# Two of eight shared feed-forward chunks computed at the end of attention, with the shared weights split there

## The chip, the cores and the metric

One core of one Trainium2 chip. The metric is the device time of one execution of the whole layer in microseconds (us), as the median of several runs. The engines are TensorE (PE), VectorE (DVE), ScalarE (ACT), GpSimd (POOL) and SyncE (SP, which here only issues transfers). Each engine works through its own list of instructions in order; semaphores connect the lists.

## What is computed

```python
x = L0_attn_hidden_states                              # 4 x 1024 tokens, 512 wide
x = x + _layernorm(_L0_attn_ref(_layernorm(x), Wq, bq, Wk, bk, Wv, bv, Wo))
x = x + _layernorm(_L0_ffn_ref(_layernorm(x), gate_w, bias_corr, up_w, down_w,
                               shared_up_w, shared_down_w))
...
# _L0_ffn_ref: 32 experts of width 256, each token goes to 4, at most 256 tokens per expert
h = relu2(jnp.einsum('ecd,ehd->ech', xe, up_w))
ye = jnp.einsum('ech,edh->ecd', h, down_w)
gathered = jnp.where(valid[:, None], ye[e_flat, pos], 0.0) * topk_w
routed = gathered.reshape(T, K, D).sum(axis=1)
shared = relu2(hidden_states @ shared_up_w.T) @ shared_down_w.T   # width 1024, every token
return routed + shared
```

The attention is linear (keys and queries go through elu + 1), 16 query heads over 4 key heads. relu2 is the square of the relu. The routing picks 4 of 8 groups and then 4 of 32 experts by scores, and numbers the tokens of each expert.

## The kernel before

The 4096 tokens are 32 tiles of 128 rows, in 8 chunks of 4 tiles. Every product is made of three matmuls (`three`, L64): each operand is split into a high part, rounded for the fast path of PE, and a low part, the difference. So ACT copies the high part of an operand and DVE or POOL subtracts to get the low part. Three phases follow each other, each a block of its own with a barrier behind it.

**Attention** (`phase_attention`, L84). After eight preparatory steps `walk` (L193) goes over ten chunks c, four head groups g and four tiles t; each engine has its own `slot(c, g, t)`, which names its work of this step. Chunks 0 to 7 hold query, state and output matmuls; the work behind the output of chunk c is done one chunk later (residual, two layer norms, the turned rows, the logits) or two (placement, slots, weights, scatter of the rows to the experts), so that chunks 8 and 9 hold only these. ACT copies the output from PSUM (L575), DVE takes statistics (L813), POOL the reciprocal root (L468, L472), DVE scales (L830, L836), PE turns the rows (L1121), ACT keeps them (L584), SP writes them to `x2` (L358), PE makes logits (L1128), DVE chooses experts (L851), PE numbers tokens (L1138), DVE computes slots and weights (L921, L933), and POOL scatters rows to `slots` by 16 indirect transfers a chunk (L439). SP's list holds loads of query weights (`load_wq`, L260) and of state products (L287, L295), each behind waits.

**Experts** (`phase_experts`, L1262). 32 experts, loads one expert ahead.

**Shared and combine** (`phase_shared`, L1453). The shared weights are loaded in four pieces of two column blocks each and split in chunk 0. `walk` (L1496) runs chunks 0 and 1, a loop over 2 to 6, and chunk 7; in a chunk there are eight steps f, one for each 128 hidden units. In step f PE makes `up(c, f)` (12 matmuls of 128x512) and the `down` of two steps earlier (12 more); ACT does relu, square and the copy of the high part (L1647), DVE the low part (`hid_low`, L1702). In odd steps DVE sums the four gathered expert rows of one tile with their weights (`add_rows`, L1715); in step 1 it adds the four shared results of the chunk before (`close`, L1730). In even steps one tile of the chunk before is finished: statistics on DVE (L1739), reciprocal root on POOL (`deviation`, L1604), scaling and residual on DVE (`finish`, L1752), store by SP. POOL gathers the rows (L1593) into one of two buffers:

```python
pool.wait_ge(d_sum, due(TOPK * (n - 1)))      # tile n - 2 is summed: its buffer is free
...
if finish_due(c, f):
    deviation(*finish_due(c, f))
if f in (1, 3, 5):
    gather(c, f // 2 + 1)                     # one tile ahead of add_rows(c, f // 2)
if f == FB - 1 and not last(c):
    gather(c + 1, 0)                          # behind DVE's copy of the next indices
```

In chunk 7 all ups come first and the downs follow tile by tile.

## Time and profile before

| | |
|---|---|
| median of 3 runs | 1939.41 us (1938.57 to 1945.68) |
| profiled execution | 1937.75 us |
| its span, first to last instruction | 1936.0 us |
| PE busy | 1756.6 us, 91% |
| DVE, ACT, POOL busy | 1302.7, 690.0, 686.7 us |
| mean granted clock of PE | 0.955 |
| attention, to the first issue of the experts | 0 to 1323 us |
| experts | 1323 to 1549 us |
| shared and combine | 1549 to 1936 us |

Durations below come from the profiled execution. Times in rows count from the span's start. A row of the timeline gives start, duration, engine, line of the kernel, operation, what it writes and reads, and in brackets the idle time of that engine before it with the engine or transfer that ended it. Matmuls overlap, so the distance from start to start is their price. SPq stands for the issue of a transfer by SP. A row of a view by stages gives start:end, length, then busy us and number of instructions of PE, weight loads, DVE, ACT and POOL, then the granted clock of PE (1.00 is 2.4 GHz, 0.50 is 1.2 GHz), the share of the DMA engines and GB/s.

### The profile page before, as it was taken

What the parts mean: (1) busy time and instruction counts of PE and PEld (TensorE: products, weight loads), DVE (VectorE), ACT (ScalarE), POOL (GpSimd) and SP (SyncE); (2) the same over time, 40 slices, a digit from 0 to 9 for tenths busy, and PEclk for the clock granted to TensorE, in tenths of its full rate; (3) what the DMA queues carried; (4) which work ended last, traced back from release to release, by engine and by line L of the source; (5) the groups of instructions that cost most, each with busy time, mean ns of one, the idle gap of its engine ahead of it and who ended that gap; (6) DMA issues with size and microseconds to landing.
All of it is one profiled execution on the core that took longest, in us unless ns stands there. A gap on an engine that the chain in (4) does not pass through costs nothing. (4 is left out here: it accounts for less than half of the span.)

```text
span 1936.0 us, 27604 instructions
## 1 busy us (share of the span) xinstructions
PE 1756.6 (91%) x8625; PEld 1453.3 (75%) x8625; DVE 1302.7 (67%) x3348; ACT 690.0 (36%) x1192; POOL 686.7 (35%) x553
## 2 busy tenths in 40 slices
PE   7899999989999998999999899524999969999997
PEld 5678878878877877888877778424999758888885
DVE  5556666697677687687577585633688756666667
ACT  3334433333323333333333332102555444333332
POOL 2223221052132034124034140326777543444543
PEclk9989999999999999999999999856999979999999
DMA  5358974554564454565445555015999761232222
GB/s 194 131 187 326 350 283 170 183 210 176 202 234 164 163 200 170 186 232 192 168 159 181 223 187 186 24 56 181 323 319 325 243 212 49 83 97 72 69 63 95
DMA packets 137908, 351.71 MB, mean 182 GB/s; under 512 B 26438, under 2 KB 37574, under 8 KB 126280
## 3 DMA queue, kind: packets, MB, share of 16 engines
q1 hardware_dynamic: 99688, 305.40, 45.2%
q10 hardware_dynamic: 17632, 33.04, 4.7%
q0 software_dynamic: 20480, 11.94, 2.2%
q8 instruction: 55, 0.90, 0.2%
q14 instruction: 53, 0.43, 0.1%
HBM read 254.51 MB, written 150.99 MB: 209 GB/s over the span
## 5 line engine op out<-in xcount | busy, mean ns | idle before, releaser
L66 PE MATMUL a_out_ps<-a_mo,a_st 128*128 128x512 f32 x512 | 218.7, 427 | 0.0
L66 PE MATMUL a_q_ps<-a_wq,a_xq 128*128 128x512 f32 x512 | 203.6, 398 | 4.4 <-DMA a_wq<-wq_split 4.3
L734 DVE SCALAR_TENSOR_TENSOR a_sq<-a_q_exp,a_sq 128x512 f32<-128x512 f32 x128 | 92.6, 724 | 166.6 <-ACT a_sq L568 165.9
L68 PE MATMUL a_out_ps<-a_mo,a_st 128*128 128x512 f32 x512 | 204.0, 398 | 0.0
L67 PE MATMUL a_q_ps<-a_wq,a_xq 128*128 128x512 f32 x512 | 203.8, 398 | 0.0
L67 PE MATMUL a_out_ps<-a_mo,a_st 128*128 128x512 f32 x512 | 203.7, 398 | 0.0
L68 PE MATMUL a_q_ps<-a_wq,a_xq 128*128 128x512 f32 x512 | 202.9, 396 | 0.0
L566 ACT ACTIVATE a_q_exp<-a_q_ps 128x512 f32<-128x512 f32 x128 | 76.7, 599 | 322.4 <-PE a_q_ps L68 309.2
L1600 POOL DMA_INDIRECT s_got<-expert_rows,s_slot x128 | 147.9, 1156 | 116.4 <-DVE s_slot L1768 59.4
L430 POOL TENSOR_TENSOR a_wo<-a_raw,a_wo 128x512 fp32r<-128x512 f32 x64 | 83.1, 1299 | 278.3 <-ACT a_wo L548 277.9
L445 POOL DMA_INDIRECT slot_rows<-a_x_norm,a_slot_of x112 | 118.6, 1059 | 137.8 <-DVE a_xt_norm L943 106.9
L744 DVE SCALAR_TENSOR_TENSOR a_q_exp<-a_sq,a_ksum 128x128 f32<-128x128 f32 x512 | 163.5, 373 | 0.0
L759 DVE TENSOR_TENSOR a_st<-a_tr_ps,a_st 128x512 fp32r<-128x512 f32 x128 | 88.1, 688 | 102.3 <-ACT a_st L573 102.2
L413 POOL TENSOR_TENSOR a_rstd<-a_mv,a_power 128x1 f32<-128x1 f32 x32 | 17.7, 552 | 339.9 <-DVE a_mv L677 337.0
L573 ACT ACTIVATE a_st<-a_tr_ps 128x512 fp32r<-128x512 f32 x128 | 76.6, 599 | 136.2 <-PE a_tr_ps L1095 135.4
L66 PE MATMUL s_up_ps<-s_xt_h,s_up_h 128*128 (+1 forms) x256 | 101.7, 397 | 20.1 <-DVE s_xt_l L1680 15.3
L66 PEld LDWEIGHTS a_q_ps<-a_wq,a_xq 128*128 128x128 f32 x512 | 98.4, 192 | 27.7 <-DMA a_wq<-wq_split 5.7
L67 PEld LDWEIGHTS a_q_ps<-a_wq,a_xq 128*128 128x128 f32 x512 | 98.1, 192 | 22.5
L68 PEld LDWEIGHTS a_out_ps<-a_mo,a_st 128*128 128x128 f32 x512 | 97.0, 190 | 23.8
L68 PEld LDWEIGHTS a_q_ps<-a_wq,a_xq 128*128 128x128 f32 x512 | 98.0, 191 | 21.6
L67 PEld LDWEIGHTS a_out_ps<-a_mo,a_st 128*128 128x128 f32 x512 | 97.8, 191 | 15.0
L66 PEld LDWEIGHTS a_out_ps<-a_mo,a_st 128*128 128x128 f32 x512 | 97.8, 191 | 15.0 <-DVE a_st L759 0.5
(248 smaller groups left out, 4611.0 us busy)
## 6 DMA issues: line engine op xcount, KB each, us to landing
a_wq<-wq_split SPq DMA_DIRECT2D x56, 1024.0 KB, 6.9
kv_wo_split<-a_mo SPq DMA_DIRECT2D x16, 1536.0 KB, 6.2
a_mo<-kv_wo_split SPq DMA_DIRECT2D x16, 1536.0 KB, 7.7
x_turned_split<-a_xt SPq DMA_DIRECT2D x32, 512.0 KB, 2.6
a_xq<-x_turned_split SPq DMA_DIRECT2D x32, 512.0 KB, 5.4
slot_rows<-a_x_res SPq DMA_DIRECT2D x8, 2048.0 KB, 13.7
e_x_in<-slot_rows SPq DMA_DIRECT2D x32, 512.0 KB, 5.7
e_up<-in_up SPq DMA_DIRECT2D x32, 512.0 KB, 5.9
```

What stands on the lines that cost most here:

```text
L66: pe.matmul(out, lhs[0], rhs[0], start=first, stop=False, skip_group_check=True)
L67: pe.matmul(out, lhs[0], rhs[1], start=False, stop=False, skip_group_check=True)
L68: return pe.matmul(out, lhs[1], rhs[0], start=False, stop=last, skip_group_check=True)
L413: pool.tensor_tensor(rstd[:, :], mv[:, 1:2], power[:, 0:1], ALU.pow).then_inc(p_rstd, 1)
L430: pool.tensor_tensor(wo[:, k % 2, 1, :], raw[:, k % 2, :], wo[:, k % 2, 0, :].bitcast(F32), ALU.subtract).then_inc(p_wo, 1)
L445: pool.indirect_dma_start(slots, bass.IndirectOffsetOnAxis(ap=slot_of[:, t, k:k + 1], axis=0), norm_rows(e)[:, t, :], None, bounds_check=N ...
L566: act.activation(q_exp[:, :], q_ps[:, :], ACT.Exp).then_inc(a_q, 1)
L573: act.activation(st[:, s % 2, 0, :], tr_ps[:, :], ACT.Copy).then_inc(a_th, 1)
L734: dve.scalar_tensor_tensor(out=sq[:, s % 2, :], in0=q_exp[:, :], scalar=1.0, in1=sq[:, s % 2, :], op0=ALU.min, op1=ALU.add).then_inc(d_sq, 1)
L744: last = dve.scalar_tensor_tensor(out=q_exp[:, at], in0=sq[:, s % 2, at], scalar=1.0, in1=ksum[:, b % 2, g * D:(g + 1) * D], op0=ALU.mult, ...
L759: dve.tensor_tensor(st[:, s % 2, 1, :], tr_ps[:, :], st[:, s % 2, 0, :].bitcast(F32), ALU.subtract).then_inc(d_tl, 1)
L1600: pool.indirect_dma_start(got[:, r, k, :], None, rows, bass.IndirectOffsetOnAxis(ap=slot[:, t, k:k + 1], axis=0), bounds_check=NSLOT - 1, ...
```

## The change

Chunks 0 and 1 of the shared feed-forward (`FIRST = 2`) move from the last phase to the end of attention. The split shared weights get a home of 16 blocks of 1024 columns that lives through all phases; in attention its first blocks also serve as the key and value weights and other buffers that are done with by then. In chunk 7 of attention SP loads eight pieces of the shared weights, ACT and POOL split them at the steps of `STAGED`. From then on `walk` names the order by hand: eighteen `fill(k)` stand between the routing steps of the last chunk or behind them. Fill k holds the up of column block k (two chunks of eight), its relu, square and split on ACT and DVE, and the down of block k - 2. The turned rows of the two chunks are loaded again from `x2` and split on ACT and POOL (`turned_high`, `turned_low`). The two results go to memory (`y_first`).

The last phase has no weights to load and only six chunks, with no loop. The eight tiles of the first two chunks ("old" tiles) still need their expert rows, sums, layer norm and residual: they are interleaved at the steps of `OLD_AT`, where their shared part is loaded and DVE adds the rows to it. Gathers are issued two tiles ahead in the order in which they are summed, with the indices read in place.

```diff
+FIRST = 2
+SFB = FS // P
+PIECES = SFB // 2
+STAGED = {(0, 0): 0, (1, 2): 1, (1, 3): 2, (2, 0): 3, (2, 1): 4, (2, 2): 5, (3, 2): 6, (3, 3): 7}
...
-        def walk(prep, slot):
+        def walk(prep, slot, fill):
...
-            for c in range(NCH + 2):
+            for c in range(NCH):
                 for g in range(G):
                     for t in range(TPC):
                         slot(c, g, t)
+            slot(NCH, 0, 0)
+            fill(0)
+            slot(NCH, 0, 1)
+            fill(1)
+            slot(NCH, 0, 2)
+            slot(NCH, 0, 3)
+            fill(2)
+            slot(NCH, 1, 0)
+            slot(NCH, 1, 1)
+            fill(3)
+            slot(NCH, 1, 2)
+            fill(4)
+            slot(NCH, 1, 3)
+            slot(NCH, 2, 0)
+            slot(NCH, 2, 2)
+            slot(NCH, 2, 3)
+            fill(5)
+            slot(NCH, 3, 0)
+            fill(6)
+            slot(NCH, 3, 1)
+            slot(NCH, 3, 2)
+            slot(NCH, 3, 3)
+            fill(7)
+            slot(NCH + 1, 0, 0)
+            fill(8)
+            slot(NCH + 1, 0, 1)
+            for k in range(9, FIRST * SFB + 2):
...
+                if (c, g, t) == (NCH - 1, 0, 0):
+                    sp.wait_ge(p_wo, HPG * G * NCH // 2)
+                    load_weight(0)
+                    load_weight(1)
+                if c == NCH - 1 and (g, t) in STAGED:
+                    load_weight(STAGED[g, t] + 2)
+                if (c, g, t) == (NCH - 1, 2, 3):
+                    load_turned(0)
...
+            def load_weight(i):
+                if i < 2 * PIECES:
+                    sp.wait_ge(p_sw, max(i - 1, 0))
+                    if i < PIECES:
+                        sp.dma_start(weight_stage(i).rearrange("p (b n) -> p b n", b=KC),
+                                     up_piece(d["shared_up"], i)).then_inc(in_sw[i % 2], 16)
...
+            def weight_low(i):
+                pool.wait_ge(a_sw, i + 1)
+                pool.tensor_tensor(weight_part(shared_w, i, 1), weight_stage(i),
+                                   weight_part(shared_w, i, 0).bitcast(F32), ALU.subtract).then_inc(p_sw, 1)
...
+                if c == NCH - 1 and (g, t) in STAGED:
+                    weight_low(STAGED[g, t])
+                if c == NCH - 1 and g == 3:
+                    turned_low(0, t)
...
+            def fill(k):
+                if 2 <= k < 2 + TPC:
+                    turned_low(1, k - 2)
...
+            def weight_high(i):
+                act.wait_ge(in_sw[i % 2], 16 * (i // 2 + 1))
...
+
...
+            def fill(k):
+                if k < FIRST * SFB:
+                    act.wait_ge(t_fu, k + 1)
+                    act.wait_ge(a_first, 3 * k)
+                    act.wait_ge(d_sqn, LIVE)
+                    act.activation(q_exp[:, :], (q_ps, tr_ps)[k % 2][:, :], ACT.Relu).then_inc(a_first, 1)
+                    act.wait_ge(a_first, 3 * k + 1)
+                    act.wait_ge(d_fh, k)
+                    act.wait_ge(t_tr, LIVE)
+                    act.activation(sq[:, 0, :], q_exp[:, :], ACT.Square).then_inc(a_first, 1)
+                    act.wait_ge(a_first, 3 * k + 2)
+                    act.wait_ge(t_fd, max(TPC * (k - 1), 0))
+                    act.activation(wq[:, k % 2, 0, :], sq[:, 0, :], ACT.Copy).then_inc(a_first, 1)
+                if 2 <= k < 2 + TPC:
+                    turned_high(1, k - 2)
+                if k in (SFB + 1, 2 * SFB + 1):
+                    a = k // SFB - 1
+                    act.wait_ge(st_slots, 16 * TOPK * TPC * (NCH - 1))
+                    act.wait_ge(st_fy, 16 * a)
+                    for t in range(TPC):
+                        act.wait_ge(t_fd, TPC * (SFB * a + SFB - 1) + t + 1)
+                        act.activation(x_norm[:, t, :], out_ps[t][:, :], ACT.Copy).then_inc(a_fy, 1)
+
...
+            def fill(k):
+                if k < FIRST * SFB:
+                    dve.wait_ge(a_first, 3 * k + 3)
+                    dve.wait_ge(t_fd, max(TPC * (k - 1), 0))
+                    dve.tensor_tensor(wq[:, k % 2, 1, :], sq[:, 0, :], wq[:, k % 2, 0, :].bitcast(F32),
+                                      ALU.subtract).then_inc(d_fh, 1)
...
+            def first_up(k):
+                a, f = k // SFB, k % SFB
...
+                pe.wait_ge(p_ft, TPC * (a + 1))
+                pe.wait_ge(p_sw, f // 2 + 1)
+                if k < 2:
+                    pe.wait_ge(a_q, 2 * LIVE)
+                    pe.wait_ge(d_tl, LIVE)
+                else:
...
+            def first_down(k):
+                a, f = k // SFB, k % SFB
+                pe.wait_ge(d_fh, k + 1)
...
+            def fill(k):
+                if k < FIRST * SFB:
+                    first_up(k)
+                if k >= 2:
+                    first_down(k - 2)
...
+        OLD_AT = {(0, 0): 0, (0, 2): 1, (0, 4): 2, (0, 6): 3, (1, 4): 4, (2, 4): 5, (3, 4): 6, (4, 4): 7}
...
+        def finish_due(c, f):
+            owner, t = (c - 1, f // 2 - 1) if f >= 2 else (c - 2, TPC - 1)
+            return (owner + FIRST) * TPC + t if f % 2 == 0 and owner >= 0 else None
...
+                if finish_due(c, f) is not None:
+                    finishes.append(finish_due(c, f))
+                if (c, f) in OLD_AT:
+                    gathers.append(OLD_AT[c, f])
+                    finishes.append(OLD_AT[c, f])
+                if f % 2 == 1:
+                    gathers.append((c + FIRST) * TPC + f // 2)
+        finishes += [NT - TPC - 1] + [NT - TPC + t for t in range(TPC)]
+        g_at = {n: i for i, n in enumerate(gathers)}
...
-            def gather(c, t):
-
-                n, r = c * TPC + t, t % 2
-                pool.wait_ge(d_slot, c + 1)
-                pool.wait_ge(d_sum, due(TOPK * (n - 1)))
...
+            def gather(i):
+                if i < NT:
+                    n, r = gathers[i], i % 2
+                    pool.wait_ge(d_sum, max(TOPK * (i - 1), 0))
+                    for k in range(TOPK):
+                        pool.indirect_dma_start(got[:, r, k, :], None, rows,
+                                                bass.IndirectOffsetOnAxis(ap=slot_all[:, n, k:k + 1], axis=0),
+                                                bounds_check=NSLOT - 1, oob_is_err=False).then_inc(in_rows[r], 16)
...
+            def deviation(n):
+                i = f_at[n]
+                r = i % 2
+                pool.wait_ge(d_stat, 3 * i + 3)
+                pool.wait_ge(d_z, max(i - 1, 0))
...
-            def slot_work(c, f):
-                if finish_due(c, f):
-                    deviation(*finish_due(c, f))
-                if f in (1, 3, 5):
-                    gather(c, f // 2 + 1)
-                if f == FB - 1 and not last(c):
...
+            def slot(c, f):
+                if finish_due(c, f) is not None:
+                    deviation(finish_due(c, f))
+                if (c, f) in OLD_AT:
+                    gather(g_at[OLD_AT[c, f]] + 2)
+                    deviation(OLD_AT[c, f])
+                if f % 2 == 1:
+                    gather(g_at[(c + FIRST) * TPC + f // 2] + 2)
...
-            def slot_work(c, f):
+            def slot(c, f):
                 hid_low(c, f)
...
+                if finish_due(c, f) is not None:
+                    statistics(finish_due(c, f))
+                    finish(finish_due(c, f))
+                if (c, f) in OLD_AT:
+                    add_rows(OLD_AT[c, f])
+                    statistics(OLD_AT[c, f])
+                    finish(OLD_AT[c, f])
                 if f % 2 == 1:
-                    add_rows(c, f // 2)
-                if finish_due(c, f):
-                    statistics(*finish_due(c, f))
-                    finish(*finish_due(c, f))
-                if f == FB - 1 and not last(c):
-                    indices(c + 1)
+                    add_rows((c + FIRST) * TPC + f // 2)
```

## Rows read from the trace of the kernel before

**Rows 1.** Stages of the span: us, busy of each engine, granted clock, DMA, GB/s.

```profile
1293.00:1323.00 30.00, 1.19 (x4) 0.93 (x4) 4.31 (x15) 0.00 (x0) 15.66 (x16) 0.50 0.03 4
1549.00:1936.00 387.00, 356.90 (x1536) 291.38 (x1536) 249.56 (x432) 143.19 (x232) 169.42 (x162) 0.97 0.29 92
```

**Rows 2.** The same view, one chunk of the loop of the shared stage.

```profile
1689.30:1733.95 44.65, 43.84 (x194) 35.94 (x193) 29.47 (x54) 16.97 (x29) 21.21 (x20) 1.00 0.28 88
```

**Rows 3.** Timeline of PE, shared stage: start, us, operation. Last chunk; then the first matmul.

```profile
1872.15 0.39 PE L66 MATMUL s_up_ps<-s_xt_h,s_up_h 128*128 128x512 f32 x1
1874.87 0.39 PE L66 MATMUL s_down_ps<-s_down_h,s_hid_h 128*128 128x512 f32 x1
...
1560.23 0.77 PE L66 MATMUL s_up_ps<-s_xt_h,s_up_h 128*128 128x512 f32 x1 [15.27 <-DVE s_xt_l L1680]
```

**Rows 4.** Timeline of DVE and POOL, shared loop, last column of one row chunk.

```profile
1651.54 2.33 DVE L1727 SCALAR_TENSOR_TENSOR s_y<-s_got,weight_all,s_y 128x512 f32<-128x512 f32 x3
...
1654.82 1.04 POOL L1600 DMA_INDIRECT s_got<-expert_rows,s_slot  x1 [6.80 <-DVE s_slot L1768]
...
1660.08 0.57 POOL L1608 TENSOR_TENSOR s_rstd<-s_mv,s_power 128x1 f32<-128x1 f32 x1
1660.80 0.55 DVE L1758 TENSOR_SCALAR s_z<-s_y,s_mv,s_rstd 128x512 f32 x1 [2.43 <-POOL s_rstd L1608]
1662.10 0.68 DVE L1710 TENSOR_TENSOR s_hid_l<-s_hid,s_hid_h 128x512 fp32r<-128x512 f32 x1
1662.70 2.47 DVE L1737 TENSOR_TENSOR s_y<-s_y,s_down_ps 128x512 f32 x4
...
1674.04 2.52 DVE L1727 SCALAR_TENSOR_TENSOR s_y<-s_got,weight_all,s_y 128x512 f32 x3
```

**Rows 5.** Timeline of POOL, start of the experts: half of one weight.

```profile
1330.31 2.35 POOL L1336 TENSOR_TENSOR e_up_l<-e_up,e_up_h 128x1024 fp32r<-128x1024 f32 x1 [10.17 <-DVE e_up_h L1390]
```

**Rows 6.** Timeline of the tail of attention.

```profile
1237.01 1.27 DVE L821 BATCH_NORM_STATS2 a_stats<-a_acc 128x6 f32<-128x512 f32 x2
1239.54 1.04 POOL L445 DMA_INDIRECT slot_rows<-a_x_norm,a_slot_of  x1 [72.52 <-DVE a_xt_norm L943]
...
1269.36 1.08 PE L1124 MATMUL a_kb_ps<-a_ident,a_raw 128*128 128x128 f32 x4 [29.15 <-DVE a_raw L842]
...
1276.68 7.01 PE L1134 MATMUL a_kb_ps<-a_gate,a_xt_norm 128*128 128x32 f32 x32 [0.78 <-ACT a_xt_norm L590]
...
1284.04 0.23 DVE L858 TENSOR_SCALAR a_ex<-a_ex 128x128 f32<-128x128 f32 x1 [13.46 <-ACT a_ex L595]
...
1297.27 1.04 POOL L445 DMA_INDIRECT slot_rows<-a_raw,a_slot_of  x1 [28.64 <-DVE a_xt_norm L943]
...
1319.16 0.97 POOL L445 DMA_INDIRECT slot_rows<-a_raw,a_slot_of  x1 [0.30 <-issue]
1323.05 0.36 SPq L1315 DMA_DIRECT2D e_ident<-in_ident  x1
```

**Rows 7.** Timeline of SP and PE in chunk 7 of attention.

```profile
1168.63 1.68 SPq L272 DMA_DIRECT2D a_wq<-wq_split  x2
...
1175.31 0.50 PE L66 MATMUL a_q_ps<-a_wq,a_xq 128*128 128x512 f32 x1
```

**Rows 8.** Timeline of ACT and DVE, first column block of the shared stage.

```profile
1565.71 0.60 ACT L1652 ACTIVATE s_relu<-s_up_ps 128x512 f32<-128x512 f32 x1 [6.30 <-PE s_up_ps L68]
...
1567.67 0.69 DVE L1710 TENSOR_TENSOR s_hid_l<-s_hid,s_hid_h 128x512 fp32r<-128x512 f32 x1 [7.53 <-ACT s_hid_h L1662]
```

**Rows 9.** DMA issues: count, KB each, median us from issue to landing.

```profile
x_norm_turned<-a_xt_norm SPq DMA_DIRECT2D x8, 1024.0 KB, 4.8
```

**Rows 10.** Timeline of DVE, last hidden split of the kernel.

```profile
1910.06 0.68 DVE L1710 TENSOR_TENSOR s_hid_l<-s_hid,s_hid_h 128x512 fp32r<-128x512 f32 x1
```

**Rows 11.** Costliest groups: busy us, mean ns of one, idle before.

```profile
L1600 POOL DMA_INDIRECT s_got<-expert_rows,s_slot x128 | 147.9, 1156 | 116.4 <-DVE s_slot L1768 59.4
```

**Rows 12.** Waits of the shared stage: us in total, times, longest us.

```profile
DVE s_z L1758 <- POOL s_rstd L1608: 39.8, 32, 6.5
```

More of the change, by code:

```diff
@@ L668, in _ @@
+            walk(prep, slot, fill)
         @block.vector
@@ L1450, in _, with phase_shared @@
             walk(pe, slot, 2)
-def phase_shared(nc, d, x1, x2, rows, kept, out):
-    slot_all, weight_all = kept
-    FB = FS // P
+def phase_shared(nc, d, x1, x2, y_first, rows, kept, out):
+    slot_all, weight_all, shared_w = kept
+    FB = SFB
+    NB = NCH - FIRST
     with ExitStack() as ctx:
@@ L1524, in split_hidden, with walk @@
             return hid_h[:, f % 2, :], hid_l[:, f % 2, :]
-        def piece(w, p):
-            return w[:, :, p * 2 * P:(p + 1) * 2 * P] if w.shape[2] == FS else w[:, 2 * p:2 * p + 2, :]
-        def back2(c, f):
-            return (c, f - 2) if f >= 2 else (c - 1, f - 2 + FB)
+        def walk(before, slot, after):
+            before()
+            for c in range(NB):
+                for f in range(FB):
+                    slot(c, f)
+            after()
         @block.sync
@@ L1561, in result @@
[L1561 to L1573 removed]
+                load_old(0)
@@ L1618, in after @@
             def after():
-                deviation(NCH - 2, TPC - 1)
+                deviation(NT - TPC - 1)
                 for t in range(TPC):
-                    deviation(NCH - 1, t)
-            walk(pool, lambda: gather(0, 0), slot_work, after)
+                    deviation(NT - TPC + t)
+            walk(before, slot, after)
             for r in range(2):
@@ new lines, in add_rows @@
+            def add_rows(n):
+                i = g_at[n]
+                r = i % 2
+                dve.wait_ge(in_rows[r], 16 * TOPK * (i // 2 + 1))
+                for k in range(TOPK):
+                    share = weight_all[:, n, k:k + 1]
+                    if k == 0 and not old(n):
+                        if n - 2 * TPC >= FIRST * TPC:
+                            dve.wait_ge(d_z, f_at[n - 2 * TPC] + 1)
+                        dve.tensor_scalar(tile(n), got[:, r, k, :], share, None, ALU.mult).then_inc(d_sum, 1)
+                    else:
+                        if k == 0:
+                            dve.wait_ge(in_old[n % 2], 16 * (n // 2 + 1))
+                        dve.wait_ge(d_sum, i * TOPK + k)
+                        dve.scalar_tensor_tensor(out=tile(n), in0=got[:, r, k, :], scalar=share, in1=tile(n),
@@ L1798, in _ @@
+            walk(before, slot, after)
         @block.tensor
@@ L1801, in up @@
                 k = c * FB + f
-                if known(c) and c == 0:
-                    pe.wait_ge(d_up, f // 2 + 1)
                 pe.wait_ge(d_xt, (c + 1) * TPC)
-                pe.wait_ge(a_relu, due(k - 1))
+                pe.wait_ge(a_relu, max(k - 1, 0))
+                at = slice(f % 2 * P, f % 2 * P + P)
+                high, low = (weight_part(shared_w, f // 2, i).rearrange("p (b n) -> p b n", b=KC) for i in range(2))
                 for b in range(KC):
-                    at = ds(f * P, P)
-                    last = three(pe, up_ps[f % 2][:, :], (up_h[:, b, at], up_l[:, b, at]),
-                                 (xt_h[:, ds(c % 2), b, :].rearrange("p a s -> p (a s)"),
-                                  xt_l[:, ds(c % 2), b, :].rearrange("p a s -> p (a s)")),
-                                 first=b == 0, last=b == KC - 1)
@@ L1812, in up, with down_rows @@
-                last.then_inc(t_up, 1)
+                    last_one = three(pe, up_ps[f % 2][:, :], (high[:, b, at], low[:, b, at]),
+                                     (xt_h[:, c % 2, b, :], xt_l[:, c % 2, b, :]), first=b == 0, last=b == KC - 1)
+                last_one.then_inc(t_up, 1)
+            def down_rows(f):
+                return (weight_part(shared_w, PIECES + f // 2, i)[:, f % 2 * C:f % 2 * C + C] for i in range(2))
             def down(c, f):
-                k = c * FB + f
@@ L1838, in slot @@
                 up(c, f)
-                if (not known(c) or c > 0 or f >= 2) and not (last(c) and f >= 2):
-                    down(*back2(c, f))
+                if f >= 2 and not last(c):
+                    down(c, f - 2)
+                if f < 2 and c > 0:
+                    down(c - 1, f - 2 + FB)
             def after():
```

412 lines of the change are left out of this document (220 added, 192 removed).

## Prediction

> **What bounds the kernel now.** I read the stages first. TensorE (PE) is busy almost throughout, except between the end of attention and the experts: from 1237 to 1323 us the last chunk's routing runs as one chain over VectorE (DVE), GpSimd (POOL), ScalarE (ACT) and PE, PE does 1.19 us in the last 30 us of it, and its granted clock is 0.50 [rows 1]. That hole of 86 us is what the change wants to fill. Second, the shared stage: 387 us [rows 1], and inside its loop a chunk takes 44.65 us with PE busy 43.84 of it and DVE only 29.47, POOL 21.21 [rows 2]. So before, PE sets the pace there: twelve 128x512 matmuls, one "up" or one "down", take 2.72 us at full clock [rows 3], and a chunk is sixteen of them plus about 1 us. Third, who waits for whom inside that loop, read in the timeline of one pair of steps [rows 4]: that decides whether PE still sets the pace after the change.
>
> **Part 1, staging in chunk 7 of attention.** Eight weight pieces of 512 KB are split by ACT and POOL, on POOL at 2.35 us each [rows 5], 18.8 us. POOL had nothing to do for 72.52 us before 1239.54 [rows 6], so that lies beside other work; so does ACT's half. Not free is SP's queue: each load of a piece waits for POOL's subtraction two pieces back, and the query-weight loads stand behind it. The pair of loads issued at 1168.63 feeds the matmuls of the next group, of which the third took 0.50 us instead of 0.39 at 1175.31, as one does that had to wait [rows 7]: I read no slack. Behind piece 3, SP comes to it about 1.6 us later (ACT copy, POOL subtraction 2.35, one issue), and half a megabyte is in front of it. I take 2.5 us at this place, the same for the next group, nothing elsewhere: +5 us, bounds 0 (the loads land early) and 10 (each of four such places).
>
> **Part 2, the tail.** Each engine runs its list in order, and the list now alternates routing steps with "fills" (one up, one down of an earlier column block, ACT relu, square and copy, DVE subtraction). In the shared stage relu's start to the subtraction's end is 2.65 us (1565.71 to 1568.36) [rows 8]. So a DVE step that stands behind a fill waits for PE's 2.72 plus about 2.9 us.
> - Statistics began at 1237.01 [rows 6]. Behind fill 0 they begin at 1237.1 + 2.72 + 2.9 = 1242.7, and POOL's first scatters and both root steps follow: +5.7. DVE waits for fill 1 before the other two tiles, POOL has four scatters ahead of the root: +6.1.
> - POOL also subtracts two pieces of chunk 1's x before the second root, 1.2 us each (half of 2.35) [rows 5], with hand-over 1.3: +8.7. The four transposes, at 1269.36 before [rows 6], begin at 1278.1. PE has done fills 0 to 4 and its own last output by 1237.1 + 9 x 2.72 = 1261.6 and idles 16 us, so its clock is low again.
> - Fill 5 stands before the logits: an up at low clock 5.3 us (the first twelve of the shared stage, from 1560.23 to relu at 1565.71 [rows 3, 8]) and a down of 2.72. Transposes end near 1284.6, logits start at 1292.6; they took 7.01 us at half clock [rows 6], so 3.5 at full: done at 1296.1, before at 1283.7.
> - Fill 6 stands before the choice of experts on DVE: up 4.1 (partly low clock), then 2.9: the choice starts at 1303.2 instead of 1284.04 [rows 6], +19.2. PE drains fill 7 and idles some 4 us until the placement matmuls at 1312.3.
> - After those, fill 8's up (4.1) stands before the slots: scatters start near 1322 and, as before, run 22.9 us (1297.3 to 1320.1), to 1345. They no longer end the phase. PE does: at 1320.5 it still owes seven ups and nine downs, 16 x 2.72 = 43.5, so 1364.0; ACT's last copy 1 us; SP's issue and a 1 MB store, 4.8 us to landing [rows 9]; about 1 us of barrier. The experts' first issue, at 1323.05 before [rows 6], comes at about 1371.5: +48.5 us. Lower end 42: full clock throughout, which takes away 2.5 + 1.4 + 1.4, and 1 us of barrier. Upper end 62: five of the last sixteen at low clock too (5 x 2.6 = 13). I take 48.5, nearest the full-clock rows, since PE then runs without a gap.
> So the hole does hide about half of the 32 x 2.72 = 87 us moved into it. The experts' stage itself is untouched.
>
> **Part 3, the shared stage: six chunks instead of eight.** At the old pace this gives back 2 x 44.65 = 89.3 us [rows 2], and at the start, where PE began 11.2 us after the first issue [rows 1, 3], I take 3.9 less, an estimate, since no weight loads stand between those of x any more (bounds 0 and 5). The old pace does not hold. Before, POOL issued the gathers of the next tile while DVE still summed the present one. Now a gather is two tiles ahead and waits for the summation that has just been done (it reuses its buffer), and the reciprocal root that DVE needs for its next finish stands behind it in POOL's list. That makes a closed ring over DVE and POOL, whose price one place of the old loop shows, where the gather was released late (the indices of the next chunk): the sums end at 1653.87 (1651.54 + 2.33), gathers run from 1654.82, the root at 1660.08, DVE's finish from 1660.80, the next hidden split from 1662.10 [rows 4]. From end of sums to that split: 8.23 us; split 0.6; sums of a tile 2.85 (0.48 + 2.33 and a gap). Ring: **11.7 us per pair of steps**, against 4 x 2.72 = 10.9 of PE. In the step with the four closing additions, 2.4 more (1662.70, 2.47 for four) [rows 4]: 14.1.
> An old tile (whose shared part is already in memory) goes round the ring a second time inside the same pair: sums 3.05 (four multiply-adds of 0.77), hand-over 0.9, four gathers 5.2, root and hand-over 0.7, finish 1.3 = 11.2, so 22.9 for that pair.
> - Chunk 0, an old tile in each pair, no closing and no finish of its own: first sums end 30.6 us after the stage's start (x turned at 7.2, up at low clock and hidden split 8.1 [rows 3, 8], old tile 11.8, split and own sums 3.5). Then per pair, POOL holding two gathers and waiting for DVE: 6.1 + 5.5 + 0.75 + 1.3 + 0.6 + 2.85 = 17.1, three times: 81.9.
> - Chunk 1: first pair 11 (nothing to finish), 11.7, 22.9, 11.7 = 57.3. Chunks 2 to 4: 14.1 + 11.7 + 22.9 + 11.7 = 60.4 each, 181.2. Total 320.4.
> - Chunk 5: 14.1 + 11.7 + 11.7 + 7.0 (no gather left) = 44.5; its last hidden split ends 2.9 us earlier, at 362.0. From the last hidden split (1910.06 + 0.69) to the end of the span were 25.2 us [rows 10], unchanged. End: **387.2 us** after the start, before 387.0 [rows 1].
> So 93 us given back by PE are taken by the ring: about 0. Bounds: 8 less (releases and gathers at their shortest, 11.4 per turn), 17 more (gathers at their mean, 1.16 us [rows 11] + 0.3 each, for 28 turns).
> The Trainium skill (GPSIMD Engine Reference, Specifications) says that POOL shares its SBUF interfaces with DVE and contends with DVE instructions of two SBUF inputs. By that rule sums are cheap while POOL waits for them, and the trace agrees: three multiply-adds took 2.33 us with POOL idle and 2.52 beside a gather [rows 4]. By the dearer price the ring would be 11.9.
>
> **Sum.** 1936.0 + 5 + 48.5 + 0.2 = 1989.7 us of span, +53.7. The profiled execution is 1937.75, 1.75 above its span; the median of the runs is 1939.41. With the same difference: **1993 us**.
>
> **Rivals.**
> R1, faster: the gathers stay beside the compute and PE sets the pace of the shared stage. For it: PE was busy 43.84 of 44.65 and POOL only 21.21 [rows 2]. Then 1936.0 + 5 + 48.5 - 89.3 - 3.9 = 1896.3, median about 1900. It decides from the point where a turn of the ring with its old tile falls below 10.9 us. Against it: DVE's waits for the root come to 39.8 us, the longest 6.5 [rows 12], and those that I followed are the ones where gathers stood before the root, as at 1660.80. The Trainium skill (Trainium Kernel Development and Optimization, Best Practices) says to double-buffer so that DMA overlaps compute; the gathers are double-buffered here, and by that rule alone R1 comes true.
> R2, the ring binds only where an old tile is: plain pairs keep 10.9. Then chunk 0 is 81.9, four chunks are 3 x 10.9 + 22.9 + 1 = 56.6 each, the last 40.7 to its last split, and 25.2: 374 us, 13 less than forecast, median about 1980.
> R3, nothing is hidden: routing and fills only take turns, or the clock stays low through the fills: tail +87 to +95, median about 2035.
>
> **How the numbers follow.** Forecast with R2 as its lower flank 0.80 (R2 alone 0.10), R1 0.11, R3 0.05, and 0.04 for a mixture that ends near the time before. A measurement of this kernel tells about 0.5% from no change, 1930 to 1949. Faster 0.12, same 0.03, slower 0.85. Range: R2 with the lower ends of parts 1 and 2 gives 1980 - 5 - 6.5 = 1968, with part 3's 8 as well 1960; all upper ends give 1993 + 5 + 13.5 + 17 = 2028. So 1960 to 2028, which leaves out R1, R3 and the mixture.
>
> **What would show it.** The experts' first issue near 1376 on the new trace; PE idle about 16 us before the transposes; the last work of attention being PE's downs, a copy and a store, with the scatters done 25 us earlier. In the shared stage: chunks near 60 us, PE busy some 70%, DVE's waits for the root, 39.8 us in sum before [rows 12], above 100. Wrong it is if chunks come at 45 us (R1), or if the experts start before 1350 or after 1400.

## The result, and the profile after

The changed kernel takes 1990.6 us (median of four, 1981.6 to 1999.0), the kernel before 1939.6 us (1938.6 to 1945.7): ratio 1.0255, interval 1.0198 to 1.0313, so slower by 2.6% (2.0 to 3.1). The profiled execution took 1981.63 us with a span of 1979.8; it is the lowest of the four, so sums made against it stand some 9 us under the median.

The view by stages of the changed kernel (columns as in [rows 1]): the end of attention, the last phase, and one of its chunks with an old tile.

```profile
1330.00:1370.00 40.00, 40.00 (x173) 32.21 (x172) 6.62 (x15) 15.02 (x25) 17.31 (x16) 1.00 0.10 30
...
1603.50:1979.80 376.30, 306.07 (x1152) 239.42 (x1152) 216.74 (x384) 100.73 (x168) 158.55 (x162) 0.87 0.28 83
1737.26:1795.72 58.46, 49.28 (x194) 38.91 (x193) 34.28 (x62) 16.91 (x29) 24.38 (x25) 0.91 0.25 76
```

PE is busy without a gap in the last 40 us of attention, where it did 1.19 us in 30 before [rows 1]: that hole is filled. The last phase has 1152 matmuls instead of 1536 and is only 10.7 us shorter, 376.3 instead of 387.0 [rows 1]. A chunk of it takes 58.5 us instead of 44.65 [rows 2]; PE is busy 49.3 of them at a granted clock of 0.91.

Where the time went, from starts of rows in both traces. "Chunk 7" runs from the query transposes ten turns ahead of the last ones to the last ones (1164.93 to 1235.08 before; a turn is one set of query transposes), "tail" from there to the experts' first issue.

| stretch | before, us | after, us | difference | forecast |
|---|---|---|---|---|
| up to chunk 7 | 1164.93 | 1163.00 | -1.9 | 0 |
| chunk 7 | 70.15 | 79.05 | +8.9 | +5 |
| tail | 87.97 | 135.59 | +47.6 | +48.5 |
| experts | 225.95 | 225.86 | -0.1 | 0 |
| last phase | 387.0 | 376.3 | -10.7 | +0.2 |
| span | 1936.0 | 1979.8 | +43.8 | +53.7 |

The timeline of the changed kernel with the ends of these stretches and the steps of the routing chain between them, in order of time (start, duration, engine, line, operation):

```profile
1242.05 1.05 PE L1272 MATMUL a_tr_ps<-a_ident,a_sq 128*128 128x128 f32 x4
...
1250.56 1.28 DVE L989 BATCH_NORM_STATS2 a_stats<-a_acc 128x6 f32<-128x512 f32 x2
...
1287.29 1.09 PE L1301 MATMUL a_kb_ps<-a_ident,a_raw 128*128 128x128 f32 x4 [17.04 <-DVE a_raw L1012]
...
1300.12 3.65 PE L1311 MATMUL a_kb_ps<-a_gate,a_xt_norm 128*128 128x32 f32 x32
...
1310.80 0.22 DVE L1028 TENSOR_SCALAR a_ex<-a_ex 128x128 f32<-128x128 f32 x1
...
1330.25 1.04 POOL L562 DMA_INDIRECT slot_rows<-a_raw,a_slot_of  x1 [27.37 <-DVE a_xt_norm L1113]
...
1353.78 0.97 POOL L562 DMA_INDIRECT slot_rows<-a_raw,a_slot_of  x1 [0.31 <-issue]
...
1370.30 2.62 ACT L832 ACTIVATE a_x_norm<-a_out_ps 128x512 f32<-128x512 f32 x4 [2.89 <-PE a_out_ps L68]
...
1377.64 0.35 SPq L1530 DMA_DIRECT2D e_ident<-in_ident  x1
```

The last turn began 6.97 us later than before. Counted from it, the statistics come 6.6 us later than in [rows 6], the four transposes 11.0 (after 17.0 us of idle PE), the choice of experts 19.8, the scatters 26.0. The scatters end near 1354.8, 15 us before PE's last down, which ScalarE's copies (1370.30) and the store follow.

The last phase: a plain pair of steps, hidden split to hidden split, on DVE and on POOL, and then the splits that end a pair with closing additions (1759.19) and one with an old tile (1781.03).

```profile
1733.90 0.69 DVE L1895 TENSOR_TENSOR s_hid_l<-s_hid,s_hid_h 128x512 fp32r<-128x512 f32 x1
...
1735.02 2.33 DVE L1916 SCALAR_TENSOR_TENSOR s_y<-s_got,weight_all,s_y 128x512 f32<-128x512 f32 x3
...
1744.04 0.55 DVE L1947 TENSOR_SCALAR s_z<-s_y,s_mv,s_rstd 128x512 f32<-128x512 f32 x1 [4.49 <-POOL s_rstd L1819]
...
1745.23 0.68 DVE L1895 TENSOR_TENSOR s_hid_l<-s_hid,s_hid_h 128x512 fp32r<-128x512 f32 x1
...
1759.19 0.69 DVE L1895 TENSOR_TENSOR s_hid_l<-s_hid,s_hid_h 128x512 fp32r<-128x512 f32 x1
...
1781.03 0.69 DVE L1895 TENSOR_TENSOR s_hid_l<-s_hid,s_hid_h 128x512 fp32r<-128x512 f32 x1
```

```profile
1738.14 1.32 POOL L1810 DMA_INDIRECT s_got<-expert_rows,slot_all  x1 [5.47 <-DVE s_y L1916]
...
1743.43 0.57 POOL L1819 TENSOR_TENSOR s_rstd<-s_mv,s_power 128x1 f32<-128x1 f32 x1
```

The sums end at 1737.35; the four gathers that waited for them (5.47 us of idle POOL) run from 1738.14, the root follows at 1743.43, and DVE finishes at 1744.04 after 4.49 us of waiting. The turn takes 11.33 us (1733.90 to 1745.23), with closing additions 13.96, with an old tile 21.84. DVE's waits for the root in the whole phase (us, times, longest; before 39.8 us [rows 12]):

```profile
DVE s_z L1947 <- POOL s_rstd L1819: 125.3, 32, 7.0
```

### The profile page after: what moved, and what is told of

The parts are those of the page before. It is cut to its first block and busy times, and to the rows that moved or that the text cites. A ratio compares the mean times of both kernels' runs of the same rounds, so it can differ in the third digit from the quotient of the medians.

```text
span 1979.8 us, 26830 instructions
## 1 busy us (share of the span) xinstructions
PE 1791.8 (91%) x8625; PEld 1472.4 (74%) x8625; DVE 1305.1 (66%) x3316; ACT 693.4 (35%) x1200; POOL 706.9 (36%) x569
## 5 line engine op out<-in xcount | busy, mean ns | idle before, releaser
L1810 POOL DMA_INDIRECT s_got<-expert_rows,slot_all x128 | 136.6, 1067 | 185.8 <-DVE s_y L1916 127.6
L536 POOL TENSOR_TENSOR shared_weights<-a_raw,shared_weights 128x512 fp32r<-128x512 f32 x64 | 83.2, 1301 | 275.8 <-ACT shared_weights L673 275.4
L912 DVE SCALAR_TENSOR_TENSOR a_q_exp<-a_sq,a_ksum 128x128 f32<-128x128 f32 x512 | 178.5, 402 | 0.0
L66 PE MATMUL a_out_ps<-a_mo_high,a_st 128*128 128x512 f32 x320 | 135.2, 422 | 0.0
L68 PE MATMUL a_out_ps<-a_mo_high,a_st 128*128 128x512 f32 x320 | 127.6, 399 | 0.0
L67 PE MATMUL a_out_ps<-a_mo_high,a_st 128*128 128x512 f32 x320 | 127.4, 398 | 0.0
L66 PE MATMUL s_down_ps<-shared_weights,s_hid_h 128*128 128x512 f32 x176 | 81.1, 461 | 49.5 <-DVE s_hid_l L1895 37.9
L66 PE MATMUL s_up_ps<-s_xt_h,shared_weights 128*128 128x512 f32 x192 | 79.8, 416 | 18.5 <-DVE s_xt_l L1880 11.4
L921 DVE TENSOR_TENSOR a_sq<-a_sq,a_rn 128x512 f32<-128x512 f32 x128 | 92.7, 724 | 4.4
L1551 POOL TENSOR_TENSOR e_up_l<-e_up,e_up_h 128x1024 fp32r<-128x1024 f32 x32 | 76.7, 2397 | 46.0 <-DVE e_up_h L1605 46.0
```

Source lines behind the costliest of these rows:

```text
L66: pe.matmul(out, lhs[0], rhs[0], start=first, stop=False, skip_group_check=True)
L67: pe.matmul(out, lhs[0], rhs[1], start=False, stop=False, skip_group_check=True)
L68: return pe.matmul(out, lhs[1], rhs[0], start=False, stop=last, skip_group_check=True)
L536: pool.tensor_tensor(wo[:, k % 2, 1, :], raw[:, k % 2, :], wo[:, k % 2, 0, :].bitcast(F32), ALU.subtract).then_inc(p_wo, 1)
L912: last = dve.scalar_tensor_tensor(out=q_exp[:, at], in0=sq[:, s % 2, at], scalar=1.0, in1=ksum[:, b % 2, g * D:(g + 1) * D], op0=ALU.mult, ...
L921: dve.tensor_tensor(tokens(sq[:, s % 2, :]), tokens(sq[:, s % 2, :]), rn[:, :].rearrange("p (j a) -> p j a", a=1).to_broadcast([P, HPG, D] ...
```

## The experiments

**E1, the order in POOL's list.** Gathers, buffers and waits stay; only the place of a gather changes.

```diff
-                if (c, f) in OLD_AT:
-                    gather(g_at[OLD_AT[c, f]] + 2)
-                    deviation(OLD_AT[c, f])
-                if f % 2 == 1:
-                    gather(g_at[(c + FIRST) * TPC + f // 2] + 2)
+                if f % 2 == 0 and (c, f) != (0, 0):
+                    own = (c + FIRST) * TPC + f // 2 - 1
+                    gather(g_at[own] + 2)
+                if (c, f) in OLD_AT:
+                    deviation(OLD_AT[c, f])
+                    gather(g_at[OLD_AT[c, f]] + 2)
```

> Edit to the changed kernel: in GpSimd's list of the last phase each gather is issued behind the next reciprocal root instead of ahead of it; the same gathers, the same two buffers. Ring theory (a gather that waits for the sums just done stands between the sums and the next root, and so a turn of VectorE and GpSimd sets the pace): plain pairs of steps fall from 11.3 us to TensorE's 11.0 to 11.2, pairs with an old tile from 21.8 to 15 or less, the first chunk's pairs from 17 to 12; the last phase from 376 us to about 303 (296 to 315), VectorE's waits for the root from 125 us to below 50, the time to about 1920 us (1905 to 1935). Rival (the old tiles' own work on VectorE or the number of gathers is the limit, whatever their order): the last phase stays above 355 us and the time above 1965.

1908.3 us (1898.9 to 1917.2), ratio to the kernel before 0.9843 (0.9799 to 0.9887): some 80 us less than the changed kernel, and 1.6% under the kernel before. Its stages (the last phase, one chunk with an old tile) and DVE's waits for the root:

```profile
1605.00:1897.10 292.10, 271.64 (x1152) 216.69 (x1152) 219.26 (x384) 101.97 (x168) 165.02 (x162) 0.98 0.34 107
1710.51:1755.31 44.80, 44.80 (x193) 36.04 (x192) 34.79 (x61) 17.02 (x29) 25.24 (x26) 1.00 0.33 100
```

```profile
DVE s_z L1948 <- POOL s_rstd L1819: 23.8, 32, 1.8
```

The last phase falls from 376 to 292 us, a little under the range that was expected. PE is busy 44.80 of 44.80 us in a chunk that holds five tiles instead of four: it sets the pace again, and the old tile costs it nothing. The rival that the old tiles' own work is the limit has fallen.

**E2, a third buffer.** The order stays; the wait is for sums long done.

```diff
-        got = sb("got", [P, 2, TOPK, C])
+        got = sb("got", [P, 3, TOPK, C])
...
-                    n, r = gathers[i], i % 2
-                    pool.wait_ge(d_sum, max(TOPK * (i - 1), 0))
+                    n, r = gathers[i], i % 3
+                    pool.wait_ge(d_sum, max(TOPK * (i - 2), 0))
...
```

> Edit to the changed kernel: three buffers for gathered rows instead of two, the order of GpSimd's list as it was. A gather then waits for the sums of three tiles back, long done, and not for those just done. Ring theory: the last phase loses as much as with the other order, within 10 us (about 303, at most 318). Rival (it is the position in the list, since four gathers of 1.3 us stand before the root in any case): the last phase stays above 350 us.

1904.1 us (1901.3 to 1909.3), ratio 0.9815 (0.9783 to 0.9847). The last phase in the view by stages:

```profile
1608.00:1899.50 291.50, 272.89 (x1152) 217.94 (x1152) 219.10 (x384) 101.79 (x168) 166.48 (x162) 0.97 0.35 108
```

291.5 us, as in E1. Either cut opens the ring: the gather behind the root, or the gather free of the sums just done. The cause is the two together, a wait on those sums ahead of the root in one list.

**E6, the ring alone, in the kernel before.** One wait is made one tile stricter; there are no old tiles and nothing else is moved.

```diff
-                pool.wait_ge(d_sum, due(TOPK * (n - 1)))
+                pool.wait_ge(d_sum, due(TOPK * n))
```

> Edit to the kernel before: a gather waits for the sums of the tile just summed (one tile later than its buffer needs), and nothing else is changed: no old tiles, no second place for chunks 0 and 1. Ring theory: a chunk of the shared loop goes from 44.65 us to about 48 (14.0 and three times 11.3), in six chunks about 20 us, so 1959 us (1952 to 1966). Rival (the old tiles alone make the last phase long): 1940 us, no change.

1984.3 us (1980.4 to 1988.1), ratio 1.0225 (1.0189 to 1.0262): 41 us for one wait. The shared stage and one chunk of its loop, and DVE's waits for the root, 119.8 us where they were 39.8 [rows 12]:

```profile
1548.50:1978.80 430.30, 373.36 (x1536) 302.79 (x1536) 247.76 (x432) 143.24 (x232) 160.59 (x162) 0.92 0.26 83
1707.31:1757.25 49.94, 45.54 (x189) 37.14 (x188) 29.30 (x53) 16.72 (x28) 19.76 (x20) 0.93 0.26 79
```

```profile
DVE s_z L1758 <- POOL s_rstd L1608: 119.8, 32, 6.7
```

The ring needs no old tile, so the rival has fallen. The size was twice what was expected: a chunk of the loop takes 49.9 us, not 48, and the last chunk, which the expectation left out, takes 72.7 us from its first hidden split to the end (1906.14 to 1978.8) where it took 59.0 (1877.03 to 1936.0).

**E3, short subtractions on POOL in chunk 7.** POOL subtracts 16 of the 1024 columns of each weight piece and leaves out the others. One run.

```diff
-                pool.tensor_tensor(weight_part(shared_w, i, 1), weight_stage(i),
-                                   weight_part(shared_w, i, 0).bitcast(F32), ALU.subtract).then_inc(p_sw, 1)
+                pool.tensor_tensor(weight_part(shared_w, i, 1)[:, 0:16], weight_stage(i)[:, 0:16],
+                                   weight_part(shared_w, i, 0)[:, 0:16].bitcast(F32), ALU.subtract).then_inc(p_sw, 1)
```

> Edit to the changed kernel: GpSimd subtracts 16 of the 1024 columns of each of the eight weight pieces in chunk 7 of attention; the low parts of the other columns are left out. Theory (GpSimd's subtraction of 2.4 us holds up a VectorE instruction that runs beside it, 0.28 us become 2.5): these instructions are back at 0.3 us, the last output tile is copied about 7 us earlier, and the experts' first issue comes at about 1369 us instead of 1377.6. Rival (SyncE's queue behind its waits is what delays chunk 7, as forecast): at most 2 us earlier, since SyncE still waits for ScalarE's copies.

First the changed kernel: DVE and POOL in the last turns of chunk 7.

```profile
1226.27 2.49 POOL L541 TENSOR_TENSOR shared_weights<-a_raw,shared_weights 128x1024 fp32r<-128x1024 f32 x1 [7.46 <-ACT shared_weights L803]
...
1226.42 2.48 DVE L912 SCALAR_TENSOR_TENSOR a_q_exp<-a_sq,a_ksum 128x128 f32<-128x128 f32 x1
...
1234.66 3.69 DVE L1088 TENSOR_TENSOR a_earlier<-a_earlier,a_chosen 128x32 f32<-128x32 f32 x3
1234.74 2.34 POOL L541 TENSOR_TENSOR shared_weights<-a_raw,shared_weights 128x1024 fp32r<-128x1024 f32 x1 [4.72 <-ACT shared_weights L803]
...
1237.04 1.26 POOL L546 TENSOR_TENSOR a_xq<-a_sk,a_xq 128x512 fp32r<-128x512 f32 x1
```

A multiply that takes 0.28 us by itself takes 2.48 when it starts beside a subtraction of POOL: it ends at 1228.90, POOL at 1228.76. The three small additions take 3.69 (0.64 at 1319.04), up to POOL's end at 1238.30. Five more multiplies take 2.5 us each, one beside each of the five earlier pieces of this stretch. The waits of PE between 1160 and 1250 us, before and after, show what it cost:

```profile
PE a_kb_ps L1140 <- DVE a_earlier L918: 2.4, 1, 2.4
PE a_tr_ps L1095 <- DVE a_sq L753: 0.3, 1, 0.3
```

```profile
PE a_kb_ps L1317 <- DVE a_earlier L1088: 5.4, 1, 5.4
PE a_tr_ps L1272 <- DVE a_sq L921: 2.4, 2, 2.1
PE a_q_ps L66 <- DMA a_wq<-wq_split: 1.5, 2, 0.9
```

PE's waits for DVE go from 2.7 to 7.8 us; the loads delayed by SP's queue, which were the forecast's reason, cost 1.5. Behind the wait of 5.4 us PE's granted clock is 0.50 (1238.40 to 1244.20), and from there to the last turn PE takes 3.56 us (from 1238.49) for what took 2.18 before (2.50 from 1232.58, less a wait of 0.32): 1.4 us more. With the short subtractions:

```profile
1225.84 0.31 POOL L541 TENSOR_TENSOR shared_weights<-a_raw,shared_weights 128x16 fp32r<-128x16 f32 x1 [7.46 <-ACT shared_weights L803]
...
1225.99 0.30 DVE L912 SCALAR_TENSOR_TENSOR a_q_exp<-a_sq,a_ksum 128x128 f32<-128x128 f32 x1
...
1232.06 1.81 DVE L1088 TENSOR_TENSOR a_earlier<-a_earlier,a_chosen 128x32 f32<-128x32 f32 x3
...
1232.56 1.26 POOL L546 TENSOR_TENSOR a_xq<-a_sk,a_xq 128x512 fp32r<-128x512 f32 x1 [0.30 <-ACT a_xq L808]
...
1237.34 0.60 PE L1272 MATMUL a_tr_ps<-a_ident,a_sq 128*128 128x128 f32 x4
```

The multiplies are back at 0.3 us, and chunk 7 takes 73.26 us (1164.08 to 1237.34) instead of 79.05: the hold-up was 5.8 of the 8.9 us. (Four other kernels with the staging of the changed one, E1, E2, E4 and E7, have 80.1, 79.1, 77.1 and 77.2, so either size is good to 2 us.) The three additions still take 1.81 beside the turned tile's subtraction, which was left in. The experts' first issue came at 1375.4, only 2.3 us earlier, not 9: of the 5.8 us the run's later start took 1.1, and the tail was 2.5 us longer. That part of the expectation missed.

**E5, those subtractions on DVE.** The twelve subtractions of chunk 7 (eight weight pieces, four turned tiles) stand in DVE's list. One run.

```diff
-                if c == NCH - 1 and (g, t) in STAGED:
-                    weight_low(STAGED[g, t])
...
+                if c == NCH - 1 and (g, t) in STAGED:
+                    i = STAGED[g, t]
+                    dve.wait_ge(a_sw, i + 1)
+                    dve.tensor_tensor(weight_part(shared_w, i, 1), weight_stage(i),
+                                      weight_part(shared_w, i, 0).bitcast(F32), ALU.subtract).then_inc(p_sw, 1)
...
```

> Edit to the changed kernel: the subtractions of the eight weight pieces and of the four first turned tiles in chunk 7 run on VectorE (about 1.3 and 0.7 us each) instead of GpSimd. Theory (GpSimd's subtraction blocks VectorE for its 2.4 us, so it costs VectorE more there than if VectorE did it itself): chunk 7, from 1163 to the last turn of queries, takes 74 to 77 us instead of 79.05 (73.3 with the short subtractions, 70.2 before). Rival (the subtractions cost only where VectorE waits for them in its own list): 80 us or more, since VectorE now also waits for ScalarE's copies.

```profile
1229.62 1.22 DVE L1190 TENSOR_TENSOR shared_weights<-a_raw,shared_weights 128x1024 fp32r<-128x1024 f32 x1
...
1238.92 1.06 PE L1279 MATMUL a_tr_ps<-a_ident,a_sq 128*128 128x128 f32 x4
...
1378.59 0.35 SPq L1537 DMA_DIRECT2D e_ident<-in_ident  x1
```

DVE does a piece in 1.22 us; chunk 7 takes 74.59 us (from 1164.33), as expected. But the tail took 139.7 us instead of 135.6, and the experts began 1 us later than in the changed kernel. Kernels with the same tail differ by some 2 us there (135.6, 135.7 and 137.8 in the changed kernel, E2 and E1), so a single run doesn't settle what this edit is worth by itself.

**E4, all fills behind the routing.** One run.

```diff
             slot(NCH, 0, 0)
-            fill(0)
             slot(NCH, 0, 1)
-            fill(1)
...
             slot(NCH + 1, 0, 1)
-            for k in range(9, FIRST * SFB + 2):
+            for k in range(FIRST * SFB + 2):
                 fill(k)
```

> Edit to the changed kernel: all eighteen fills stand behind the last routing step, none between. Theory (the hole hides about half of the moved work, 44 of 87 us): routing runs as in the kernel before, about 8 us later; TensorE starts the first fill near 1302 us and needs 18 turns of 5.55 us, so the experts' first issue comes at about 1408 us (1400 to 1418) instead of 1377.6. Rival (the fills between only delay the routing by what they save): 1385 us or earlier.

```profile
1243.07 1.04 PE L1263 MATMUL a_tr_ps<-a_ident,a_sq 128*128 128x128 f32 x4
...
1292.74 0.23 DVE L1019 TENSOR_SCALAR a_ex<-a_ex 128x128 f32<-128x128 f32 x1 [13.46 <-ACT a_ex L711]
...
1398.62 0.35 SPq L1521 DMA_DIRECT2D e_ident<-in_ident  x1
```

The experts' first issue comes at 1398.6 us, a tail of 155.6 us. The choice of experts starts 49.7 us behind the last turn, 49.0 in the kernel before [rows 6] and 68.8 in the changed one. So fills between the routing steps delay the routing by some 19 us, and attention still ends 20 us earlier than with the fills behind it. The expected 1408 was 10 too high: it counted 5.55 us for each of eighteen turns, although the first two hold only an up and the last two only a down.

**E7, two fills earlier.** Fills 3 to 6 stand among the second statistics, every later one two places forward. One run.

```diff
             slot(NCH, 1, 0)
+            fill(3)
+            fill(4)
             slot(NCH, 1, 1)
-            fill(3)
+            fill(5)
             slot(NCH, 1, 2)
-            fill(4)
+            fill(6)
...
```

> Edit to the changed kernel: two more fills stand ahead of the four transposes (fills 3 to 6 among the second statistics), and every later fill moves two places forward. Theory (from the transposes on TensorE's remaining fills set the end of attention, and 17 us of its idle time ahead of them can still be used): the experts' first issue comes 11 us (two turns of 5.55) to 16 us earlier, at 1362 to 1367 us. Rival (the routing chain sets the end, and more fills in it delay it further): 1377 us or later.

```profile
1277.26 9.56 DVE L1197 TENSOR_TENSOR a_wq<-a_sq,a_wq 128x512 fp32r<-128x512 f32 x1 [4.90 <-ACT a_wq L825]
...
1277.53 1.31 POOL L548 TENSOR_TENSOR a_wq<-a_x_in,a_wq 128x512 fp32r<-128x512 f32 x1
...
1283.78 2.49 POOL L556 TENSOR_TENSOR a_acc<-a_acc,a_x_res 128x512 f32<-128x512 f32 x2
...
1374.86 0.35 SPq L1532 DMA_DIRECT2D e_ident<-in_ident  x1
```

The tail takes 126.3 us, 9.3 less; this run reached the last turn 6.5 us later, so the issue itself is only 2.8 us earlier. That bears out that PE's remaining fills set the end. The gain fell short of the 11 us that were expected, and the rows show a hold-up in the chain: a subtraction of DVE that takes 0.69 us took 9.56, to 1286.82, while POOL went from one subtraction or addition to the next without a gap, seven of them, from 1277.53 to 1286.27. E8 fits this: there POOL has no subtractions at this place, the same step of DVE takes at most 3.60 us, and the tail is 14.5 us shorter than in the changed kernel.

**E8, three edits together:** those of E2, E5 and E7, with the subtractions of the other four turned tiles on DVE as well. **E9:** the same with most of chunk 6's scatters behind the second root.

```diff
             def fill(k):
-                if 2 <= k < 2 + TPC:
-                    turned_low(1, k - 2)
+                pass
```

```diff
+                    elif c == NCH:
+                        if (g, t) == (0, 1):
+                            scatter(e2, 0, 4)
+                        if (g, t) == (1, 2):
+                            scatter(e2, 4, 16)
                     elif (g, t) in SCATTERS:
                         scatter(e2, *SCATTERS[g, t])
```

> Three edits to the changed kernel together: the third buffer for gathered rows, all subtractions of the staging and of the turned tiles on VectorE instead of GpSimd, and the two earlier fills. Theory (three separate costs, which add up): last phase 291 us as with the third buffer alone, chunk 7 about 74.6 us as with VectorE's subtractions, from the last turn of queries to the experts' first issue 121 to 126 us instead of 135.6 (the earlier fills gave 126.3, and no VectorE step is held up there for 9.6 us any more); median about 1890 us (1880 to 1900) where the third buffer alone gave 1904. Rival (what one edit saves in attention is given back at its end): 1900 us or more.

> The three edits together, and 12 of chunk 6's 16 scatters stand behind the second root on GpSimd instead of ahead of chunk 7's residual additions. The routing chain then reaches the transposes about 10 us earlier. Theory (TensorE's remaining fills set the end of attention, so a shorter chain helps only through TensorE's idle time): the experts' first issue 0 to 6 us earlier than without this edit, median 1884 to 1892 us. Rival (the chain sets the end): about 10 us earlier, 1880 us or less.

E8: 1880.1 us (1877.6 to 1884.7), ratio 0.9688 (0.9671 to 0.9706): some 110 us less than the changed kernel, 3.1% less than the one before. The last turn and the experts' first issue in the timeline, and the last phase in the view by stages:

```profile
1237.30 1.05 PE L1286 MATMUL a_tr_ps<-a_ident,a_sq 128*128 128x128 f32 x4
...
1358.43 0.35 SPq L1544 DMA_DIRECT2D e_ident<-in_ident  x1
```

```profile
1584.80:1875.80 291.00, 273.34 (x1152) 217.77 (x1152) 218.94 (x384) 101.82 (x168) 166.39 (x162) 0.98 0.34 108
```

Chunk 7 takes 73.0 us, the tail 121.1, the last phase 291.0; the median lies at the lower edge of what was expected, so the savings add up. E9, expected at 1884 to 1892 us: 1884.7 us (1875.0 to 1887.8), ratio 0.9692 (0.9668 to 0.9716), no difference to E8; its tail is 122.1 us. Its transposes came only 1 us earlier behind the last turn (41.5 instead of 42.5 us), not 10: POOL's residual additions ended 27.3 us behind the last turn (E8: 36.4), but the second root then waited 10.50 us for DVE's statistics, which stand in DVE's list behind the subtractions of the fills. So the shorter chain was never tried. What E9 shows is only that this edit gives nothing here.

## Why the prediction came out as it did

**Part 3, the ring.** Shown: E1 and E2 take it apart in two ways with the same result, E6 builds it into the kernel before. The price per turn was a little high: 11.33 instead of 11.7, 13.96 instead of 14.1, 21.84 instead of 22.9. The last phase was forecast at 387.2 us and took 376.3; the largest single term of the 11 us is chunk 1, 53.0 us instead of 57.3, beside about 2 us in each of chunks 2 and 3 (58.5 instead of 60.4). The split of 8.23 us between sums and next split, taken from one place of the old loop [rows 4], was 7.9 here (1737.35 to 1745.23): the gathers took the same 5.3 us, and each hand-over 0.1 to 0.2 less. One sign missed: PE was to be busy some 70% of a chunk and was busy 84% (49.28 of 58.46 us), because the matmuls of a chunk, 43.84 us at a granted clock of 1.00 [rows 2], took longer at 0.91.

R1 was priced at a span of 1896.3 us. E1, which cuts the ring alone, has 1897.1: the rival's sum fits a kernel in which the gathers stay beside the compute, and the condition under which it holds, not its size, decided. That the two agree to 1 us is luck: chunk 7 took 10.0 us more than before and not 5, and the start of the run 3.1 less; the median of E1's runs is 1908.3 us, not about 1900. The Trainium skill (Trainium Kernel Development and Optimization, Best Practices) asks for double buffers; this kernel had them and was bound by them, because the second buffer came free only with the sums just done.

**Part 2, the tail.** +47.6 instead of +48.5. The steps came in the order and nearly at the distance forecast: PE idle 17.0 us ahead of the transposes (16), then, behind the last turn, the statistics +6.6 (5.7), the transposes +11.0 (8.7), the choice +19.8 (19.2), and PE, a copy and a store at the end. E4 shows the price inside: interleaving delays the routing by 19 us, and the tail is 20 us shorter all the same.

**Part 1 failed as a step.** "POOL had nothing to do for 72.52 us before 1239.54 [rows 6], so that lies beside other work" was wrong. Its +5 us was put on SP's queue; measured were +8.9, of which PE's waits show 1.5 on that queue and 5.1 on DVE, and the low clock behind them 1.4; E3 takes 5.8 away by shortening the subtractions alone. POOL was idle, but its subtraction holds up DVE. The kernel before had shown it, in rows that were not read: a multiply of 0.28 us took 0.78 at 1160.91, to the end of POOL's residual additions (1158.27 to 1161.55), and one took 3.39 at 1153.64, beside those from 1154.31. The Trainium skill (SBUF — State Buffer, Who interferes with whom) says that a DVE instruction with two SBUF inputs contends with a GpSimd instruction that reads SBUF, and that whoever issues first holds the shared ports for its whole instruction; the prediction weighed this contention for the gathers, and it belonged here. The traces agree in the main: 2.48 us for 0.28 behind a POOL subtraction that began 0.15 us before, and no delay for DVE's statistics, an operation of one input, 0.69 us beside POOL's additions:

```profile
1272.54 2.50 POOL L554 TENSOR_TENSOR a_acc<-a_acc,a_x_res 128x512 f32<-128x512 f32 x2
1273.93 0.69 DVE L989 BATCH_NORM_STATS2 a_stats<-a_acc 128x6 f32<-128x512 f32 x1 [11.96 <-POOL a_acc L554]
```

One input is not always enough to be free of it: a scalar step on 128x4 values, 0.17 us by itself (1239.83), took 1.11 at 1228.94, to the end of POOL's subtraction (1228.71 to 1230.02). And who was first does not settle every row: the multiply at 1153.64 began 0.67 us ahead of POOL's additions, E7's subtraction at 1277.26 0.27 us ahead of POOL's run, and both waited. These rows don't show why.

**The sum.** Terms of +8.9, +47.6 and -10.7 and 1.9 us less at the start give +43.8; the forecast had +53.7. That the median of the runs (1990.6) lies so near the forecast of 1993 is partly chance: the profiled execution, against which the sum was made, was 10 us under its forecast, and the runs of the changed kernel spread over 17 us. Part of such a spread is in attention: the kernels with the same lists up to there (the changed one, E1, E2, E4, E7) begin the last turn between 1241.9 and 1248.6 us. E9 shows one way to lose time there: a weight load kept PE waiting 1.97 us at 1207.74, its granted clock was then at the lower level (1.2 GHz) for 10 us, and chunk 6's logits, 3.65 us at this place in E8, took 6.85:

```profile
1209.00:1219.00 10.00, 10.00 (x42) 9.24 (x41) 0.69 (x1) 1.36 (x3) 0.00 (x0) 0.51 0.35 130
```

What explains the 17 us was not tried.

## What to carry to other kernels

When a transfer is moved ahead in an engine's list, ask what its wait waits for and which small step stands behind it: four gathers of 1.3 us ahead of a root of 0.6 made a ring over two engines that cost some 80 us, and moving the root ahead or adding one buffer gave it back. An engine with nothing to do is not free cover: look for a row in which its kind of work ran beside the bounding engine before its cost is put at nothing. Work that fills a hole in a chain of steps delays the chain by what each step must wait; count both, since here the chain came 19 us later and the stage still ended 20 us earlier.

## What was not expected of the hardware

A DVE operation of two inputs that met a run of POOL operations was not let in between them: it waited through seven in a row, 9.56 us for a step of 0.69 (E7), and 3.69 us with three additions through two (E3's rows of the changed kernel). DVE's own subtraction of a piece takes 1.22 us (E5) where POOL's takes 2.4 and can stop DVE as long (2.48 for 0.28), so on DVE the work costs DVE half as much as on the other engine. After 1.97 us of waiting in the middle of full load, PE's granted clock stood at 0.51 from 1209 to 1219 (E9), so a short wait can be followed by a loss longer than itself; after 1.08 us at the same place in E8 it stayed at 1.00. The length of the wait does not decide it: in E5 the clock stayed at 1.00 from 1178 to 1188 behind a wait of 1.98 us (1176.58), and was 0.79 from 1208 to 1216 behind one of 0.78 (1203.73). What decides it, these runs don't show.
